# Causal masks change engines in an eight-core two-attention transformer kernel on Trainium2

## The chip, the cores and the metric

One Trainium2 chip, all 8 cores. Each core computes one batch row of 512 tokens by 128 features; the weights go to every core and nothing is exchanged. The metric is the device time of the slowest core in microseconds (us). The engines of a core are named as in the profile: PE (TensorE; PEld is its weight load), DVE (VectorE), ACT (ScalarE), POOL (GpSimd), SP (SyncE, which issues most DMAs).

## What is computed

Six residual blocks follow each other. The two attentions are what the change touches:

```python
# block 1 ("latent"): 16 heads of 64, keys and values from a 32-wide latent
attn = einsum('bqhd,bkhd->bhqk', q, k) / sqrt(64)
attn = softmax(where(mask, attn, neg_inf), axis=-1)       # mask: key <= query
y = einsum('bhqk,bkhd->bqhd', attn, v)
# block 4 ("decayed"): 16 heads of 8
att = softmax(where(causal, q @ k.T / sqrt(8), -inf))
att = att * decay_weight_matrix(T)                        # T = 512, after the softmax
y = att @ v

x = x + 0.5 * ffn(layernorm(x));   x = x + latent(layernorm(x))
x = x + 0.5 * ffn(layernorm(x));   x = x + 0.5 * fp4_ffn(layernorm(x))
x = x + decayed(layernorm(x));     x = x + 0.5 * fp4_ffn(layernorm(x))
```

## The kernel before

Every engine has its own instruction stream, written out by hand, and engines meet in semaphores (`s.nat`, `s.mx`, `s.ex` and so on, counted up once per piece of work). Both attentions run through the same functions: `att_tensor` (PE), `att_vector` (DVE), `att_scalar` (ACT), `att_gpsimd` (POOL) and `att_sync` or `att_sync_all` (SP), with `latent` telling the two apart. In the trace the latent attention stands at about 43 to 109 us, the decayed one at about 150 to 226 us.

The 16 heads are four groups of four. A group is ten units, five for each pair of heads; a unit is one bank of 512 PSUM columns. So there are 40 units in each attention. Scores are computed twice:

- `natural(n)` computes scores with queries on the partitions (L424), into banks 0 and 1 in turn. DVE's `top(n)` takes each row's maximum from them. A unit is one piece of 512 columns (unit 0 and 2 of five), two pieces of 128 and 384 (1 and 3), or two of 256 (4); `NAT_PIECES` has the table. `natural(n)` waits until `top(n-2)` is done.
- `main(n)` computes the transposed scores, keys on the partitions, with the negated maxima as extra rows of the product, so that the maximum is already subtracted (L448). It runs 11 steps behind `natural` in the latent attention and 13 behind in the decayed one. A mask of -1e30 on the diagonal blocks is added by one more product, `mask_k` times a bf16 identity (L458). ACT then takes the exponential into `probs` (L696, L699).

Before the change the mask of the natural scores is applied by DVE: each piece is a custom instruction (L786) that adds the bf16 tile `mask_q` (512 columns wide, the forbidden part in its last 128) and takes the maximum in one pass. A second instruction, the read of its accumulator, brings the result to `nmax`, and a one-element memset (L781) stands ahead of each unit.

After five units `split_top` splits the pair's maxima into a high part (L799, a cast) and a low part (L801, a subtraction), both 128x8 in SBUF; POOL and ACT have no part in that. PE's `maxima(pair)`, six steps after the pair began, turns them by four transposes (L432), ACT copies the 4x512 result to `mrow` (L678), and one DMA carries it to the rows of `stack` or `qpair` that the main product reads (`att_sync_maxima`, L996).

Row sums of the softmax are products with a selector (`sums`, L463). In the latent attention POOL first adds the tiles of groups 0, 1 and 2 together in three instructions (`sum_tiles`: 128x1536, 128x1024, 128x512; L935, L938, L941), and PE sums the result (`sums_of_tiles`); for group 3 PE sums all tiles itself, beginning with the key block that is done first, at the step ahead of the last main product (`sums(NG - 1, KEY_ORDER[0])`). `values` is the product with the values (L522), in the order of key blocks 0, 1, 3, 2. In the decayed attention POOL and DVE multiply `probs` by the decay (L910); the values wait for that. `warm` (L198) issues products whose result nobody reads.

## Time and profile before

| | us |
|---|---|
| three runs | 261.03, 261.49, 261.83 |
| median | 261.49 |
| the profiled execution, its own time | 261.24 |
| its slowest core (core 5), first to last instruction | 259.5 |
| the other cores | 255.1 to 258.1 |

| engine, core 5 | busy us | share of the span |
|---|---|---|
| PE | 220.9 | 85% |
| DVE | 183.7 | 71% |
| POOL | 113.2 | 44% |
| ACT | 99.3 | 38% |

The profile has one execution, on its slowest core. A busy share is an average over stages whose limits differ, so the argument is made from the timeline of each engine in each attention, from the chain of waits (the work that ended last, followed backwards), and from the clock that TensorE was granted in a stretch: 1.00 is 2.4 GHz, 0.50 is 1.2 GHz. Durations of matmuls are modelled and overlap; where the step from one to the next matters, the difference of two starts is taken.

### The profile page before, as it was taken

The numbers are of one execution on the slowest core, as the hardware profiler recorded it, in microseconds if no ns is written. First come the engines' busy times: TensorE is split into PE (matmuls) and PEld (weight loads), VectorE is DVE, ScalarE is ACT, GpSimd is POOL, SyncE is SP. The second block draws the span as 40 slices with busy tenths as digits, with TensorE's granted clock in tenths as the row PEclk, the third lists the DMA queues.
The fourth block names the chain that finished last, engine by engine and source line by source line (L and its number), as shares of the span: only waits on it lengthen the run. The fifth ranks groups of instructions, "written<-read, shape, count | busy, mean of one in ns | idle before, by whom it ended". The sixth has DMA issues, their size and how long they took to land.

```text
span 259.5 us, 5102 instructions; the slowest of 8 cores (255.1 to 259.5 us)
## 1 busy us (share of the span) xinstructions
PE 220.9 (85%) x1933; PEld 166.5 (64%) x1933; DVE 183.7 (71%) x662; ACT 99.3 (38%) x193; POOL 113.2 (44%) x116
## 2 busy tenths in 40 slices
PE   7579567989989989979885789989899999997765
PEld 6369425866655657969665757656566566985654
DVE  0445892599887781537899626999988918688990
ACT  2122210328565753037221334565455464302111
POOL 2274799500739380033344204437745374033530
PEclk9859855599999999999999999999999999999997
DMA  5970049342700000030000018000000000000001
GB/s 130 224 215 10 1 68 129 47 77 51 122 6 1 4 1 3 3 38 5 1 0 0 3 39 203 3 2 5 4 3 3 4 1 3 3 0 0 3 0 40
DMA packets 8840, 9.43 MB, mean 36 GB/s; under 512 B 1872, under 2 KB 6032, under 8 KB 8784
## 3 DMA queue, kind: packets, MB, share of 16 engines
q1 hardware_dynamic: 7328, 7.80, 15.7%
q10 hardware_dynamic: 1488, 1.31, 2.1%
q8 instruction: 15, 0.25, 0.4%
q14 instruction: 9, 0.07, 0.1%
HBM read 3.74 MB, written 0.26 MB: 15 GB/s over the span
## 4 chain that ended last, share of the span: by engine, by line
DVE 47%; PE 23%; issue 19%; POOL 5%; DMA 3%; ACT 2%; SPq 0%; POOLq 0%; ACTq 0%; DVEq 0%
DVE bank L786 7%; DVE nmax L786 5%; PE bank L522 4%; DVE arena L910 3%; PE bank L448 3%; DMA x<-in_x 3%; PE bank L463 3%; DVE mm L801 3%; DVE arena L1159 3%; DVE arena L1161 2%; POOL rstd L229 2%; DVE nrm L236 2%; PE bank L648 2%; DVE mm L799 2%; DVE arena L1129 2%
## 5 line engine op out<-in xcount | busy, mean ns | idle before, releaser
L786 DVE CUSTOM_DVE_ANT_0 bank<-bank,mask_q 128x512 f32<-128x512 f32 (+3 forms) x128 | 59.6, 514 | 16.6 <-issue 16.1
L699 ACT ACTIVATE probs<-bank 128x512 f32<-128x512 f32 x64 | 37.6, 596 | 31.7 <-PE bank L458 31.1
L198 PEld LDWEIGHTS bank<-ident 128*128 128x128 f32 x326 | 45.1, 207 | 5.2 <-issue 2.1
L198 PE MATMUL bank<-ident 128*128 128x128 f32 x326 | 46.6, 291 | 1.6 <-POOL ident L1391 1.6
L910 POOL TENSOR_TENSOR arena<-probs,decay 128x384 f32<-128x384 f32 (+1 forms) x20 | 28.4, 1443 | 23.2 <-ACT probs L696 15.9
L229 POOL TENSOR_TENSOR rstd<-ve,half_neg 128x2 f32<-128x2 f32 x12 | 8.4, 701 | 47.3 <-DVE ve L222 47.3
L424 PE MATMUL bank<-kst,stack 96*128 96x512 f32 (+3 forms) x64 | 22.3, 412 | 2.9 <-DMA stack<-qpair 1.8
L935 POOL TENSOR_TENSOR arena<-probs 128x1536 f32<-128x1536 f32 x3 | 10.4, 3463 | 25.6 <-ACT probs L696 25.6
L424 PE MATMUL bank<-stack,qpair 96*128 96x512 f32 (+3 forms) x64 | 20.7, 384 | 0.9 <-DVE nmax L786 0.2
L458 PE MATMUL bank<-mask_k,ident_b 128*128 128x256 bf16 (+1 forms) x80 | 21.0, 263 | 0.0
L786 DVE DVE_READ_ACCUMULATOR2_ANT nmax<- 128x1 f32 x128 | 17.8, 139 | 0.0
L258 ACT ACTIVATE nT<-bank 128x256 f32<-128x256 f32 x12 | 4.6, 384 | 34.0 <-PE bank L252 33.9
L424 PEld LDWEIGHTS bank<-kst,stack 96*128 96x128 f32 x64 | 11.3, 207 | 9.0 <-DVE nmax L786 4.2
L1197 POOL TENSOR_TENSOR arena<-arena 128x128 f32<-128x128 f32 (+3 forms) x8 | 6.4, 794 | 23.8 <-DVE arena L1151 23.8
L448 PE MATMUL bank<-qpair,stack 100*128 100x384 f32 (+5 forms) x64 | 16.7, 329 | 0.0
L448 PE MATMUL bank<-stack,kst 98*128 98x384 f32 (+2 forms) x64 | 16.4, 324 | 0.0
L236 DVE TENSOR_SCALAR nrm<-x,mv,rstd 128x128 f32<-128x128 f32 x24 | 9.7, 446 | 8.7 <-POOL rstd L229 8.6
L910 DVE TENSOR_TENSOR arena<-probs,decay 128x384 f32<-128x384 f32 x18 | 10.8, 658 | 6.3 <-ACT probs L699 6.3
L463 PE MATMUL bank<-probs,dsel 128*32 128x128 f32 x424 | 14.8, 275 | 0.0
L424 PEld LDWEIGHTS bank<-stack,qpair 96*128 96x128 f32 x64 | 10.2, 189 | 6.7 <-DVE nmax L786 4.1
L458 PEld LDWEIGHTS bank<-mask_k,ident_b 128*128 128x128 bf16 x80 | 7.8, 97 | 8.6 <-issue 5.9
L274 PE MATMUL bank<-nT,w 128*128 128x256 f32 x32 | 10.6, 497 | 2.8 <-DMA b<-in_L_ffn_b 2.3
(159 smaller groups left out, 442.3 us busy)
## 6 DMA issues: line engine op xcount, KB each, us to landing
stack<-qpair SPq DMA_DIRECT2D x12, 256.0 KB, 4.8
decay<-in_decay SPq DMA_DIRECT2D x1, 640.0 KB
kst<-split SPq DMA_DIRECT2D x3, 192.0 KB, 3.2
qpair<-split SPq DMA_DIRECT2D x3, 192.0 KB, 3.8
probs<-in_L_attn_Wq ACTq DMA_DIRECT2D x1, 512.0 KB, 5.3
w<-in_L_ffn_W SPq DMA_DIRECT2D x2, 256.0 KB, 8.8
probs<-in_L_attn_Wout ACTq DMA_DIRECT2D x2, 256.0 KB, 10.7
x<-in_x SPq DMA_DIRECT2D x2, 128.0 KB, 6.9
```

Source lines behind the costliest of these rows:

```text
L198: pe.matmul(k.bank[bank][:, 0:P], k.ident[:, :], k.ident[:, :], start=True, stop=True)
L229: pool.tensor_tensor(k.rstd[:, half_of(a)], k.ve[:, half_of(a)], k.half_neg[:, half_of(a)], ALU.pow).then_inc(s.rstd, 1)
L236: last = dve.tensor_scalar(k.nrm[:, t, :], k.x[:, t, :], k.mv[:, t, 0:1], k.rstd[:, t:t + 1], ALU.subtract, ALU.mult)
L274: last = pe.matmul(out, k.w1[:, c * P:(c + 1) * P], k.nT[:, cols_of(a)], start=True, stop=True)
L424: last = pe.matmul(out[:, c:c + w], queries(ROWS, g, j, i * P, P), keys(ROWS, g, j, 0, w), start=True, stop=True)
L448: pe.matmul(out[:, c:c + w], keys(key_rows, g, head, j * P, P), queries(key_rows, g, head, j * P, w), start=(h, j, c) == MAIN_PIECES[u % 5 ...
L458: last = pe.matmul(diagonal, k.ident_b[:, :], mask, start=False, stop=True)
L463: return pe.matmul(k.bank[5][h * 32:(h + 1) * 32, 0:P], k.dsel[:, t * NG + g, :], src, start=first, stop=last)
L699: act.activation(k.probs[:, g % 2, head, PCOL[j]:PCOL[j] + 512], src[:, :], ACT.Exp)\
L786: last = dve.tensor_tensor_reduce(src[:, c:c + w], src[:, c:c + w], k.mask_q[:, L - w:], -1.0, -NEG, ALU.add, ALU.min, k.nmax[:, g % 2, i, ...
L910: last = eng.tensor_tensor(k.pdec[:, g % 2, h, c0:c1], k.probs[:, g % 2, h, c0:c1], k.decay[:, c0:c1], ALU.mult)
L935: pool.tensor_tensor(out, p[:, :, P:L], p[:, :, PCOL[1]:PCOL[1] + 3 * P], ALU.add)\
```

## The change

1. The natural scores' mask moves to PE, in both attentions: behind the pieces of each unit, `natural` adds one product of `mask_q` (now 128x128) and the identity on the one or two diagonal blocks. DVE's `top` is then a plain maximum of PSUM, negated; the two pieces of 256 columns go in one instruction. The memsets are gone.
2. The latent attention's transposed scores are no longer masked on PE. POOL sets the forbidden part of the exponentials to zero (`mask_keys_after`: four selections of 128x2x128 for each pair of heads, 32 in all), and row sums and values wait for that (`s.mk`). POOL's `sum_tiles(g)` stands behind the eight selections of its group, and ahead of those of the next.
3. `split_top` is gone. PE turns the unsplit maxima of a pair by one transpose to 8x128, ACT copies them (the high part), and DVE subtracts from the bank what ACT wrote (`low_maxima`, 8x128), one unit later. Two DMAs carry a pair's rows instead of one.
4. `VALUES_AFTER` of the latent attention goes from 2 to 3: the values come one step later.

```diff
-VALUES_AFTER = (2, 5)
+VALUES_AFTER = (3, 5)
+PAIR_KEYS_DONE = (2, 4, 5, 4)
...
         for h, i, c in pieces:
             j = 2 * (u // 5) + h
             w = (i + 1) * P
-            last = pe.matmul(out[:, c:c + w], queries(ROWS, g, j, i * P, P),
-                             keys(ROWS, g, j, 0, w), start=True, stop=True)
-        last.then_inc(s.nat, 1)
+            pe.matmul(out[:, c:c + w], queries(ROWS, g, j, i * P, P), keys(ROWS, g, j, 0, w),
+                      start=(h, i, c) == pieces[0], stop=False)
+        forbid(out, [c + i * P for _, i, c in pieces], k.mask_q).then_inc(s.nat, 1)
...
+    def forbid(out, diagonals, mask):
+        first = diagonals[0]
+        if len(diagonals) == 1:
+            where, what = out[:, first:first + P], mask[:, :]
+        else:
+            step = diagonals[1] - first
+            where = out[:, :].rearrange("p (n c) -> p n c", c=P)[:, first // P::step // P, :]
+            what = mask[:, :].unsqueeze(1).to_broadcast([P, 2, P])
+        return pe.matmul(where, k.ident_b[:, :], what, start=False, stop=True)
...
     def maxima(pair):
-        out = take((s.mr, pair + 1))
-        pe.wait_ge(s.nm, 2 * pair + 2)
-        for t in range(T):
-            last = pe.transpose(out[0:PAIR_ROWS, t * P:(t + 1) * P], k.mm[:, pair % 2, t, :],
-                                k.ident[:, :])
-        last.then_inc(s.mt, 1)
+        out = take((s.ml, pair + 1))
+        g, h = divmod(2 * pair, G)
+        pe.wait_ge(s.mx, PAIR_UNITS * (pair + 1))
+        pe.transpose(out[0:2 * T, 0:P], k.nmax[:, g % 2, h:h + 2, :].rearrange("p h t -> p (h t)"),
+                     k.ident[:, :]).then_inc(s.mt, 1)
...
+        if latent:
+            last.then_inc(s.main, 1)
+            return
+        forbid(out, [c for _, _, c in MAIN_PIECES[u % 5]], k.mask_k).then_inc(s.main, 1)
...
     def sums(g, j):
-        pe.wait_ge(s.ex, UNITS * g + KEYS_DONE[j])
+        if latent:
+            keys_masked(g, j)
+        else:
+            pe.wait_ge(s.ex, UNITS * g + KEYS_DONE[j])
...
-        act.activation(k.mrow[:, pair % 2, :], bank[0:PAIR_ROWS, :], ACT.Copy).then_inc(s.mr, 1)
+        act.activation(k.mrow[:, 0, pair % 2, :], bank[0:2 * T, 0:P], ACT.Copy).then_inc(s.mr, 1)
...
-        dve.memset(k.gate_dve[:, 1 + u:2 + u], 0.0)
...
-            last = dve.tensor_tensor_reduce(
-                src[:, c:c + w], src[:, c:c + w], k.mask_q[:, L - w:], -1.0, -NEG,
-                ALU.add, ALU.min, k.nmax[:, g % 2, i, j + h:j + h + 1])
+                last = dve.tensor_reduce(k.nmax[:, g % 2, j + h, i:i + 1], src[:, c:c + (i + 1) * P],
+                                         AX, ALU.max, negate=True)
...
-        dve.tensor_copy(hi.bitcast(F32R), top).then_inc(s.nm, 1)
-        dve.wait_ge(s.nm, 2 * pair + 1)
-        dve.tensor_tensor(lo, top, hi, ALU.subtract).then_inc(s.nm, 1)
+    def low_maxima(pair):
+        bank = spare.take()
+        dve.wait_ge(s.mr, pair + 1)
+        wait(dve, s.mst[pair % 2], 32 * (pair // 2))
+        dve.tensor_tensor(k.mrow[:, 1, pair % 2, :], bank[0:2 * T, 0:P],
+                          k.mrow[:, 0, pair % 2, :].bitcast(F32), ALU.subtract).then_inc(s.ml, 1)
...
+    def mask_keys_after(g, pair):
+        for j in KEY_ORDER:
+            diagonal = k.probs[:, g % 2, 2 * pair:2 * pair + 2, PCOL[j]:PCOL[j] + P]
+            pool.wait_ge(s.ex, UNITS * g + PAIR_UNITS * pair + PAIR_KEYS_DONE[j])
+            pool.affine_select(out=diagonal, in_=diagonal, compare_op=ALU.is_ge, fill=0.0, base=0,
+                               pattern=[[0, 2], [1, P]], channel_multiplier=-1).then_inc(s.mk, 1)
...
-        pool.wait_ge(s.ex, UNITS * (g + 1))
+        pool.wait_ge(s.mk, 2 * T * (g + 1))
...
-        for g in range(NG - 1):
-            sum_tiles(g)
+        for g in range(NG):
+            for pair in range(2):
+                mask_keys_after(g, pair)
+            if g < NG - 1:
+                sum_tiles(g)
...
-    sp.wait_ge(s.mr, pair + 1)
-    sp.dma_start(rows.bitcast(F32), k.mrow[:, pair % 2, :].bitcast(F32)).then_inc(s.mst[pair % 2], 16)
+    for r, ready in enumerate((s.mr, s.ml)):
+        sp.wait_ge(ready, pair + 1)
+        sp.dma_start(rows[r].bitcast(F32), k.mrow[:, r, pair % 2, :].bitcast(F32))\
+          .then_inc(s.mst[pair % 2], 16)
```

What this makes of the streams is seen best at three places. First, DVE in the latent attention, at the end of the first pair of heads and the start of the second, before (`ISA` is the custom instruction or the read of its accumulator):

```order
L781 MEMSET gate_dve 128x1 [waits l1_nat]
L786 ISA bank0,nmax<-bank0,mask_q 128x256
L786 ISA nmax 128x1
L786 ISA bank0,nmax<-bank0,mask_q 128x256
L786 ISA nmax 128x1
L799 CAST mm<-nmax 128x4x2 [waits l1_mx]
L801 TENSOR_TENSOR mm<-nmax,mm 128x4x2 [waits l1_nm]
L781 MEMSET gate_dve 128x1 [waits l1_nat]
L786 ISA bank1,nmax<-bank1,mask_q 128x512
```

And DVE around the first pair's low maxima after the change:

```order
L824 TENSOR_TENSOR qpair<-bank6,qpair 128x512 [waits l1_qst0,l1_qh]
L807 TENSOR_REDUCE nmax<-bank0 128x1 [waits l1_nat]
L807 TENSOR_REDUCE nmax<-bank0 128x1
L802 TENSOR_REDUCE nmax<-bank1 128x1 [waits l1_nat]
L816 TENSOR_TENSOR mrow<-bank7,mrow 8x128 [waits l1_mr]
```

The split of the maxima no longer stands between two pairs; in its place DVE waits, one unit into the next pair and later, for ACT's copy. Second, POOL in the latent attention, before, from the last instruction on the fourth block's weights (L1469):

```order
L1469 TENSOR_TENSOR arena<-arena 128x1120 [waits w4q]
L935 TENSOR_TENSOR arena<-probs 128x1536 [waits l1_ex]
L938 TENSOR_TENSOR arena<-arena,probs 128x4x256 [waits l1_ps]
L941 TENSOR_TENSOR arena<-arena,probs 128x4x128 [waits l1_ps]
L935 TENSOR_TENSOR arena<-probs 128x1536 [waits l1_ex]
```

The same place after:

```order
L1497 TENSOR_TENSOR arena<-arena 128x1120 [waits w4q]
L950 AFFINE_SELECT probs<-probs 128x2x128 [waits l1_ex] x8
L958 TENSOR_TENSOR arena<-probs 128x1536 [waits l1_mk]
L961 TENSOR_TENSOR arena<-arena,probs 128x4x256 [waits l1_ps]
L964 TENSOR_TENSOR arena<-arena,probs 128x4x128 [waits l1_ps]
L950 AFFINE_SELECT probs<-probs 128x2x128 [waits l1_ex] x8
```

Eight selections now stand ahead of each group's sum, and eight more (group 3's) behind the last. Third, PE in the decayed attention where the transpose of the second pair's maxima and the first main products stand. Before, from the natural product of unit 11:

```order
L424 MATMUL bank1<-stack,qpair 128x128 [waits l4_mx]
L424 MATMUL bank1<-stack,qpair 128x384
L432 MATMUL bank6<-ident,mm 4x128 [waits l4_nm,l4_v]
L432 MATMUL bank6<-ident,mm 4x128 x3
```

After, from the same product to the first main product and its mask:

```order
L427 MATMUL bank1<-stack,qpair 128x128 [waits l4_mx]
L427 MATMUL bank1<-stack,qpair 128x384
L440 MATMUL bank1<-mask_q,ident_b 128x2x128
L446 MATMUL bank6<-ident,nmax 8x128 [waits l4_mx,l4_v]
L199 MATMUL bank3<-ident 128x128
L427 MATMUL bank0<-stack,qpair 128x512 [waits l4_mx]
L440 MATMUL bank0<-mask_q,ident_b 128x128
L199 MATMUL bank3<-ident 128x128
L427 MATMUL bank1<-stack,qpair 128x128 [waits l4_mx]
L427 MATMUL bank1<-stack,qpair 128x384
L440 MATMUL bank1<-mask_q,ident_b 128x2x128
L462 MATMUL bank2<-qpair,stack 128x512 [waits l4_mst0]
```

A mask product follows each unit of natural scores, and three of four transposes are gone; here the main products keep their mask too.

## Rows read from the trace of the kernel before

**Rows 1.** Spans of the cores: the slowest one.

```profile
core 5: 259.5 us, clock 0.934
```

**Rows 2.** Chain of waits, shares by line, 44 to 108 us and 153 to 226.

```profile
by line: issue 23.5%; DVE bank L786 10.1%; PE bank L522 9.9%; PE bank L463 8.4%; PE bank L424 7.5%; PE bank L448 7.4%; DVE nmax L786 7.3%; PE bank L648 4.6%; DVE mm L799 3.9%; DVE rparts L881 3.9%; DVE rhigh L879 3.1%; PE bank L458 3.0%; PE
...
by line: issue 28.7%; DVE bank L786 14.3%; DVE arena L910 10.1%; DVE nmax L786 9.9%; DVE mm L801 8.2%; PE bank L522 5.3%; DVE mm L799 4.3%; PE bank L648 3.8%; PE bank L448 3.5%; PE bank L637 2.6%; PE bank L463 2.0%; ACT probs L699 1.5%; DVE
```

**Rows 3.** Timeline of DVE: start, us, engine, line, operation [idle before].

```profile
56.75 0.69 DVE L786 CUSTOM_DVE_ANT_0 bank<-bank,mask_q 128x512 f32<-128x512 f32 x1
...
60.98 0.69 DVE L786 CUSTOM_DVE_ANT_0 bank<-bank,mask_q 128x512 f32<-128x512 f32 x1
...
90.67 1.99 DVE L879 CAST rhigh<-rden 128x128 fp32r<-128x128 f32 x1
...
158.06 0.69 DVE L786 CUSTOM_DVE_ANT_0 bank<-bank,mask_q 128x512 f32<-128x512 f32 x1 [4.09 <-issue]
...
176.59 1.75 DVE L801 TENSOR_TENSOR mm<-nmax,mm 128x8 f32<-128x8 f32 x1
```

**Rows 4.** Groups by line and shape: count | busy us, mean ns | idle before.

```profile
L801 DVE TENSOR_TENSOR mm<-nmax,mm 128x8 f32<-128x8 f32 x16 | 7.3, 456 | 0.5
...
L799 DVE CAST mm<-nmax 128x8 fp32r<-128x8 f32 x16 | 6.5, 407 | 0.5
...
L1129 DVE TENSOR_REDUCE arena<-arena 128x22 f32<-128x352 f32 x8 | 3.7, 504 | 0.0
...
L1129 DVE TENSOR_REDUCE arena<-nrm 128x8 f32<-128x128 f32 x8 | 1.9, 281 | 0.1
```

**Rows 5.** Timeline of POOL.

```profile
20.54 0.29 POOL L1414 TENSOR_SCALAR_AFFINE_SELECT ident_b<-ident_b 128x128 bf16<-128x128 bf16 x1
...
25.34 0.98 POOL L1432 TENSOR_SCALAR_AFFINE_SELECT dsel<-dsel 128x256 f32<-128x256 f32 x2
...
66.29 3.47 POOL L935 TENSOR_TENSOR arena<-probs 128x1536 f32<-128x1536 f32 x1 [17.37 <-ACT probs L696]
...
72.28 1.29 POOL L941 TENSOR_TENSOR arena<-arena,probs 128x512 f32<-128x512 f32 x1
```

**Rows 6.** Timeline of PE, latent attention.

```profile
58.71 0.40 PE L448 MATMUL bank<-stack,kst 98*128 98x384 f32 x2
58.95 0.28 PE L458 MATMUL bank<-mask_k,ident_b 128*128 128x256 bf16 x1
58.99 0.48 PE L424 MATMUL bank<-kst,stack 96*128 96x256 f32 x2
59.31 0.40 PE L448 MATMUL bank<-stack,kst 98*128 98x384 f32 x2
...
72.58 0.60 PE L432 MATMUL bank<-ident,mm 128*4 128x128 f32 x4 [0.66 <-DVE mm L801]
...
95.31 1.08 PE L637 MATMUL bank<-rparts,bsel 128*128 128x128 f32 x8 [0.86 <-DVE rparts L881]
...
98.22 1.08 PE L463 MATMUL bank<-probs,dsel 128*32 128x128 f32 x32
```

**Rows 7.** Stretches: width, busy us of PE, PEld, DVE, ACT, POOL, then PEclk.

```profile
251.00:252.00 1.00, 0.00 (x0) 0.00 (x0) 0.97 (x2) 0.00 (x0) 0.92 (x2) 1.00 0.00 0
...
253.00:254.00 1.00, 1.00 (x6) 0.80 (x4) 0.00 (x0) 0.31 (x2) 0.00 (x0) 0.50 0.10 32
...
256.00:257.00 1.00, 0.77 (x6) 0.58 (x5) 0.19 (x1) 0.00 (x0) 0.00 (x0) 0.92 0.00 0
```

**Rows 8.** Timeline of ACT, decayed attention.

```profile
160.76 3.79 ACT L717 ACTIVATE stack<-kst,hmask 96x512 fp32r<-96x512 f32 x6 [3.73 <-DMA kst<-split]
```

**Rows 9.** Timeline of PE, decayed attention.

```profile
168.19 0.56 PE L424 MATMUL bank<-stack,qpair 96*128 96x128 f32 x2
...
200.27 0.85 PE L522 MATMUL bank<-arena,v 128*32 128x384 f32 x8 [0.58 <-DVE arena L910]
...
203.25 0.50 PE L448 MATMUL bank<-qpair,stack 104*128 104x384 f32 x2
```

More of the change, by code:

```diff
@@ L447, in main @@
             key_rows = ROWS + 2 if latent else ROWS + PAIR_ROWS * (1 + u // PAIR_UNITS)
-            pe.matmul(out[:, c:c + w], keys(key_rows, g, head, j * P, P),
-                      queries(key_rows, g, head, j * P, w),
-                      start=(h, j, c) == MAIN_PIECES[u % 5][0], stop=False)
-        first, more = MAIN_PIECES[u % 5][0][2], len(MAIN_PIECES[u % 5])
-        step = MAIN_PIECES[u % 5][-1][2] - first
-        if more == 1:
-            diagonal, mask = out[:, first:first + P], k.mask_k[:, :]
-        else:
-            diagonal = out[:, :].rearrange("p (n c) -> p n c", c=P)[:, first // P::step // P, :]
-            mask = k.mask_k[:, :].unsqueeze(1).to_broadcast([P, 2, P])
-        last = pe.matmul(diagonal, k.ident_b[:, :], mask, start=False, stop=True)
-        last.then_inc(s.main, 1)
+            last = pe.matmul(out[:, c:c + w], keys(key_rows, g, head, j * P, P),
+                             queries(key_rows, g, head, j * P, w),
+                             start=(h, j, c) == pieces[0], stop=latent and (h, j, c) == pieces[-1])
+        if latent:
+            last.then_inc(s.main, 1)
+            return
+        forbid(out, [c for _, _, c in MAIN_PIECES[u % 5]], k.mask_k).then_inc(s.main, 1)
     def row_sum(g, h, t, src, first, last):
@@ L847, in att_vector @@
             project(g)
-        if maxima_at(n - 1) is not None:
-            spare.take()
+        pair = maxima_at(n - 1)
+        if pair is not None:
+            low_maxima(pair)
         if not latent:
@@ L971, in rows @@
         heads = slice(2 * pair, 2 * pair + 2)
-        att_sync_maxima(sp, k, s, pair, k.stack[ROWS:ROWS + 2, heads, :])
+        att_sync_maxima(sp, k, s, pair, [k.stack[ROWS + r:ROWS + r + 1, heads, :] for r in range(2)])
     for g in range(2):
@@ L1016, in att_sync_all @@
         r = ROWS + PAIR_ROWS * (pair % 2)
-        att_sync_maxima(sp, k, s, pair, k.qpair[r:r + PAIR_ROWS, pair // 2, :])
+        att_sync_maxima(sp, k, s, pair, [k.qpair[r + 2 * low:r + 2 * low + 2, pair // 2, :]
+                                         for low in range(2)])
 def unit_x(a):
@@ L1416, in selectors @@
                     .then_inc(picked, 1)
-                last = k.mask_q[:, L - P:]
-                pool.affine_select(out=last, in_=last, compare_op=ALU.is_ge,
+                pool.affine_select(out=k.mask_q[:, :], in_=k.mask_q[:, :], compare_op=ALU.is_ge,
                                    fill=NEG, base=0, pattern=[[-1, P]], channel_multiplier=1)\
```

48 lines of the change are left out of this document (25 added, 23 removed).

## The prediction

> **What bounds the kernel now.** I read the spans first: core 5 is the slowest [rows 1], and the profiled execution takes 261.24 us, 1.74 more than that span and 0.25 under the median of 261.49. All sums below are made on core 5's timeline; I assume the 1.74 stays.
>
> Then the chain of waits in the two attentions, since nothing else changes [rows 2]. In the decayed one it runs through DVE nearly throughout: the custom maxima (L786), the decay (L910) and the split of the maxima (L799, L801: 12.5% of 73 us). In the latent one DVE leads only until about 72 us; from there PE leads, with one stretch of DVE's L879 and L881.
>
> Two things in DVE's timeline matter. A pair of heads costs it 4.23 us (60.98 - 56.75). And some tiny instructions are very long: L801, 128x8, takes 1.75 us once, and L879, 128x128, takes 1.99 [rows 3]; the means of L799 and L801 are 0.41 and 0.46 us [rows 4], where an undisturbed one takes 0.17. In the timeline each long one stands while POOL works, and ends with a POOL instruction. They all read SBUF only. DVE's maxima, which read PSUM, show nothing of this.
>
> **DVE's side.** Removed for each pair: 8 custom instructions with their reads, 5 memsets, L799 and L801. Added: 7 plain maxima and one 8x128 subtraction. The nearest row for a maximum is L1129: 504 ns for 352 elements, 281 for 128, so 1.0 ns an element, and 0.67 us for 512 [rows 4]. As neighbours overlap by some 0.07, the seven take about 3.2 us, the subtraction 0.2: 3.4 instead of 4.23, and 3.7 with handovers. The stalls are what L799 and L801 take above 0.17 each: 16 x (0.407 - 0.17) + 16 x (0.456 - 0.17) = 8.4 us over both attentions, and by the timeline 2.1 of it in the latent one. They go entirely if the new subtraction, which reads PSUM, isn't held; if it is, half stays. I take none.
>
> The Trainium skill (VectorE: DVE Perf Modes, the section on the TRN2 errata) charges a fixed 120 cycles for an instruction from PSUM against 58 from SBUF, where my price comes from an SBUF row. By it seven maxima over 2560 columns would be (7 x 120 + 2560) / 0.96 = 3.5 us, an estimate; the sum below would barely move, as PE and POOL set the pace. No row here has a plain maximum from PSUM.
>
> **Latent attention: the start.** Until 51 us the clock is 0.50 and PE sets the pace. Five masks (1024 columns) at 1.2 GHz cost about 0.9 us. The next three pairs give it back on DVE (0.5 each, but SP's queue waits with the copies of the third group's queries behind the low row's DMA, and the third pair is held by a projection). So the exponential of group 0's last unit ends within 0.6 us of where it ended before, near 66.2. Then one selection: POOL starts its first sum at 66.4, before 66.29 [rows 5].
>
> **Latent attention: POOL.** One group's sum takes 72.28 + 1.29 - 66.29 = 7.3 us [rows 5]. From 66.4 on POOL's queue is never empty: sum 0, eight selections, sum 1, eight, sum 2, and five of group 3, after which PE may begin `sums` for group 3. That is 3 x 7.3 plus 21 selections. A selection of 2x128 isn't in the trace. The bounds are 0.29 us for 128x128 and 0.98 / 2 = 0.49 for 256 elements in sixteen rows of 16 [rows 5]. I take 0.44, nearer the upper end since the element count is the same. POOL is there at 66.4 + 21.9 + 9.2 = 97.5 (94.4 to 98.6).
>
> PE began these sums at 98.22 [rows 6]. Before that it waited 0.66 and 0.86 us for DVE, which goes, and saves three transposes of four in four pairs, 1.3 us: it would arrive at 95.2. The mask products only move from main to natural here. So PE comes 2.3 us too early and waits (3 to 4 if a maximum that it waited for elsewhere comes sooner); its last part starts at 97.6, **0.6 us earlier than before**. The two behind it: the last main's selection (0.44) is hidden under 2 us of sums and values.
>
> The wait has a second price, the clock. At 250.5 to 252.7 us PE stands idle for 2.2 us, and from 253 on the granted clock is 0.50; it is back in the slice 256:257 (0.92) [rows 7]. What follows 97.6 is 10 us of dense PE work that sets the end. A stretch of 3.3 us at half clock costs 1.7. So **latent: -0.6 + 1.7 = +1.1 us**; without the fall -0.6; at worst (selections 0.49, 7 us at half clock, as at 44 to 51) +4.
>
> **Decayed attention.** The first low row waits for ACT's copy, and ACT is at its mask copies until 160.76 + 3.79 = 164.55 [rows 8]. DVE begins at 158.06 as before [rows 3], has eight units of 0.66 ahead of `low_maxima(0)`, reaches it at 163.4 and stands until ACT's copy ends near 164.8, 1.4 us, with the maxima of unit 8 behind it. This uses up what the first pairs gain: unit 13, at 168.19 before, starts 0.3 us earlier.
>
> Units 13 to 39 took 203.25 - 168.19 = 35.1 us [rows 9]. PE's own work there: 27 steps of natural, main and mask at 0.60 each when they follow each other directly (59.31 - 58.71, rows 6) and about 0.76 before another operation, 0.70 on average, is 18.9; five sets of transposes at 0.44 are 2.2; 160 products of row sums at 1.0 us for 32 are 5.2; six blocks of values, the like of the 0.78 us one at 200.27, are 4.0. Sum 30.3; 4.8 us it waited for DVE. After: a mask more for each step. Its columns are 128 or 256, 0.05 to 0.11 us; 58.99 - 58.95 shows that the next product comes at once. I take 0.10 with handover, 2.7 us (1.8 to 6.2, the upper end from 0.23 us, a whole mask product unhidden). Transposes -1.6. PE still waits twice for DVE's decays (0.84 and 0.58 before), and 0.5 elsewhere. 31.4 + 1.9 = 33.3: gain 1.8. In the last part PE saves its wait for L801 (0.6) and 0.3 of transposes: 0.8. **Decayed: -0.3 - 1.8 - 0.8 = -2.9 us** (-4.5 to +0.3).
>
> Elsewhere nothing is worth a term: a shorter memset of `mask_q` lies ahead of a wait of POOL of 3.1 us.
>
> **Forecast.** 1.1 - 2.9 = -1.8 us: 259.4 for the profiled execution, **259.7** against the median, faster by 0.7%.
>
> **Rivals.**
> A, slower: POOL's queue and the cold clock. The mechanism is the one above with other sizes. POOL's 21 selections at 0.49 end 1 us later, the first sum starts 0.6 later, and the half clock lasts 5 to 7 us instead of 3.3 (2.5 to 3.5 us): latent +3 to +4.5. It decides from +2.9 on, where it takes all of the decayed gain. 262.0 to 264. For it: POOL has no slack once the first sum starts. Against: PE's idle time is only just as long as the one in rows 7.
>
> B, PE eats the gain in the decayed attention: the mask products cost 0.2 each or more; that gain falls to 0 to 1, total 261.0 to 262.5. For it: PE is busy in nearly all of that stretch. Against: the main masks show a step of 0.04.
>
> C, cheap selections: at 0.29 to 0.35 POOL arrives at 94.4 to 95.7, PE hardly waits and the clock doesn't fall: latent -2.5 to -3, total 255.6 to 256.1. For it: the 128x128 row. Against: the row of the same size.
>
> D, the clock holds through a wait of about 2 us, all else as forecast: 258.0. For it: rows 7 have one idle stretch of this length, and one case doesn't fix what the next does. Against: that one fell.
>
> That the masks don't move isn't possible: the order of instructions shows them moved. That the new subtraction is held by POOL as L801 is (it has one SBUF operand): +1 to +2 in both attentions, inside B. The Trainium skill (GPSIMD Engine Reference, the table of its properties) names as contending with GpSimd DVE instructions in a two-port mode or with two SBUF inputs. By that rule neither the maxima nor the subtraction is held, and the sum stays as above; rows 3 agree for L801 (1.75 us, two SBUF inputs) and L879 (1.99 us, a cast in SBUF).
>
> **How the numbers follow.** Chances: forecast 0.38, A 0.20, B 0.14, C 0.10, D 0.18. About 0.3%, 0.8 us, is what a measurement of this kernel can tell from no change. Faster by more (under 260.7): the forecast with most of its own spread, C and D: 0.60. Same: 0.16, the upper side of the forecast and the lower of B. Slower: A and most of B: 0.24. The range 256.0 to 263.2 leaves out part of C and the worst of A.
>
> **What would show it.** L799 and L801 gone and no 8x128 subtraction above 0.4 us; the maxima of 512 columns at 0.6 to 0.7 us; POOL without a gap from 66 to 100 us and selections of 0.4 to 0.5 us; PE idle by 1.5 to 4 us just ahead of group 3's first sums, and a granted clock of 0.50 after it; ACT's first `mrow` copy at 164.5, with DVE idle ahead of it; PE and no longer DVE on the chain between 168 and 203. The forecast is wrong if POOL shows gaps in that stretch, if the clock falls at no place or twice, or if the decayed attention is not shorter.

## The result and the profile after

The changed kernel takes 264.22 us (median of 20 runs, 261.81 to 271.1), the kernel before beside it 261.62. The ratio is **1.0097 (1.0072 to 1.0123)**: slower by 1%, where the prediction had faster by 0.7%, and outside its range. The profiled execution of after took 261.81 us, the fastest of the 20. Medians are over all executions; ratios leave out those in which half of the chip, or all of it, ran slower at a lower clock.

Slowest core and chain of waits (the work that ended last, followed backwards) of after, for 44 to 112 us (latent attention) and 153 to 226 us (decayed):

```profile
core 2: 260.1 us, clock 0.908
...
by line: PE bank L427 18.6%; PE bank L462 15.9%; PE bank L538 14.2%; PE bank L472 9.1%; PE bank L440 6.3%; DMA stack<-mrow 6.1%; PE bank L664 4.3%; PE bank L199 3.7%; DVE rparts L896 3.6%; PE bank L653 2.8%; issue 2.7%; PE bank L563 2.2%; D
...
by line: PE bank L427 13.1%; PE bank L462 12.7%; PE bank L538 11.1%; DVE arena L925 9.4%; PE bank L472 9.2%; PE bank L440 8.5%; SPq L1039 5.5%; ACT stack L733 5.2%; DMA kst<-split 4.2%; issue 2.8%; PE bank L199 2.7%; PE bank L653 2.6%; DVE 
```

DVE has left the head of both chains [rows 2 had it there], and a transfer stands in the latent one that was not in before: `stack<-mrow`, 6.1% of 68 us, 4.1 us. The mean granted clock is 0.908 where it was 0.934 [rows 1].

Measured from the first natural product to the end of the last output product (mean of the cores), the decayed attention takes 65.6 us instead of 69.1, **3.6 less; 2.9 were predicted**. The latent attention takes 69.8 instead of 65.3, **4.5 more; 1.1 were predicted**. The stretch between them is 0.7 longer; no run explains that. Together this is 1.7 (the mean span goes from 256.9 to 258.6); the other 0.9 between the two medians is not in this fast execution. Of the miss, 3.4 us lie in the latent attention. Its parts, in us; the landmarks are PE's first natural product, its first, third and eighth transposition of maxima, its first product with `rparts` (the reciprocals of the first half) and the end of the output product:

| kernel | to 1st transp. | 1st to 3rd | 3rd to 8th | to `rparts` | to the end |
|---|---|---|---|---|---|
| before | 8.7 | 9.4 | 27.9 | 5.7 | 13.7 |
| after | 9.6 | 10.7 | 29.2 | 6.1 | 14.3 |

Where it begins: SyncE's queue, before (core 5) and after (core 2).

```profile
53.59 0.72 SPq L996 DMA_DIRECT2D stack<-mrow  x1
54.36 1.20 SPq L961 DMA_DIRECT2D stack<-qpair  x2
58.46 0.65 SPq L996 DMA_DIRECT2D stack<-mrow  x1
```

```profile
51.43 2.35 SPq L1024 DMA_DIRECT2D stack<-mrow  x2
53.83 1.27 SPq L987 DMA_DIRECT2D stack<-qpair  x2
56.24 1.42 SPq L1024 DMA_DIRECT2D stack<-mrow  x2
```

Before, the copies of the third group's queries (`stack<-qpair`, 256 KB each) were issued 0.77 us after the first pair's rows, and the second pair's rows 4.10 after the copies. Now SyncE waits for the low row between the two DMAs of pair 0; the copies come 2.40 us after the first row, and the next rows 2.41 after the copies, while these are still being moved: the second copy landed at 60.12. The second pair's low row, issued at 56.98, is there at 61.16, 4.2 us later; before, its rows were issued at 58.46 and PE used them at 61.42 without a wait, 3.0 at most. PE and the clock (columns of the stretches: width; busy us of PE, PEld, DVE, ACT, POOL; granted clock; DMA share; GB/s), core 2 of after:

```profile
58.97 0.45 PE L427 MATMUL bank<-kst,stack 96*128 96x128 f32 x2
59.26 0.28 PE L440 MATMUL bank<-mask_q,ident_b 128*128 128x256 bf16 x1
61.16 0.50 PE L462 MATMUL bank<-stack,kst 98*128 98x512 f32 x1 [1.62 <-DMA stack<-mrow]
61.49 0.27 PE L446 MATMUL bank<-ident,nmax 128*8 128x128 f32 x1
61.52 0.47 PE L427 MATMUL bank<-kst,stack 96*128 96x512 f32 x1
```

```profile
55.00:60.00 5.00, 4.54 (x26) 2.91 (x25) 4.24 (x10) 3.70 (x7) 1.36 (x4) 1.00 0.95 151
60.00:65.00 5.00, 3.84 (x18) 3.03 (x18) 3.13 (x8) 2.31 (x5) 0.65 (x2) 0.75 0.11 13
65.00:70.00 5.00, 5.00 (x21) 3.27 (x24) 3.08 (x7) 2.63 (x6) 4.23 (x4) 0.50 0.69 106
70.00:75.00 5.00, 5.00 (x31) 2.53 (x23) 1.54 (x3) 1.28 (x3) 4.84 (x6) 0.73 0.25 53
```

The DMA engines are at 0.95 from 55 to 60. PE's first transposed product of the second pair waits 1.6 us for its rows, and from 62.5 to 73 PE runs at 1.2 GHz although its own work is dense again. This happens on all eight cores (half clock from 62 to 64 until 70 to 74) and on none in before, where the clock stays at 1.00 from 52 us on. In that state PE has 21 matmuls in 5 us; before, on core 5, it has 37:

```profile
65.00:70.00 5.00, 5.00 (x37) 2.98 (x39) 3.97 (x24) 3.31 (x7) 3.63 (x2) 1.00 0.86 144
```

The end of the latent attention, PE and DVE of core 2 after:

```profile
97.35 1.08 PE L653 MATMUL bank<-rparts,bsel 128*128 128x128 f32 x8 [1.55 <-DVE rparts L896]
98.27 0.44 PE L462 MATMUL bank<-stack,kst 98*128 98x512 f32 x1
...
100.53 1.95 PE L472 MATMUL bank<-probs,dsel 128*32 128x128 f32 x32
```

```profile
93.79 0.91 DVE L894 CAST rhigh<-rden 128x128 fp32r<-128x128 f32 x1
94.74 2.46 DVE L896 SCALAR_TENSOR_TENSOR rparts<-rhigh,minus_low,rden 128x128 fp32r<-128x128 f32 x1
```

The last row sums (L472, 100.53) start without a wait, 0.3 us after the fifth selection of the last group has ended; on four other cores it is 0.07. PE's wait for `rparts`, 0.86 in [rows 6], did not go but grew to 1.55, and on four cores the clock falls a second time behind it. POOL, and DVE's new instructions:

```profile
91.15 3.46 POOL L958 TENSOR_TENSOR arena<-probs 128x1536 f32<-128x1536 f32 x1
94.70 2.36 POOL L961 TENSOR_TENSOR arena<-arena,probs 128x1024 f32<-128x1024 f32 x1
97.14 1.27 POOL L964 TENSOR_TENSOR arena<-arena,probs 128x512 f32<-128x512 f32 x1
98.36 1.85 POOL L950 TENSOR_SCALAR_AFFINE_SELECT probs<-probs 128x256 f32<-128x256 f32 x5
```

```profile
L950 POOL TENSOR_SCALAR_AFFINE_SELECT probs<-probs 128x256 f32<-128x256 f32 x32 | 12.3, 408 | 22.2 <-ACT probs L715 17.7 <-ACT probs L712 4.4
```

```profile
L802 DVE TENSOR_REDUCE nmax<-bank 128x1 f32<-128x512 f32 x32 | 22.0, 688 | 14.5 <-PE bank L440 13.9
...
L816 DVE TENSOR_TENSOR mrow<-bank,mrow 8x128 fp32r<-8x128 f32 x16 | 4.3, 271 | 3.8 <-ACT mrow L694 3.8
```

```profile
170.41 0.73 DVE L807 TENSOR_REDUCE nmax<-bank 128x1 f32<-128x128 f32 x2
171.07 1.49 DVE L802 TENSOR_REDUCE nmax<-bank 128x2 f32<-128x512 f32 x2
172.56 0.76 DVE L807 TENSOR_REDUCE nmax<-bank 128x1 f32<-128x128 f32 x2
173.23 0.69 DVE L802 TENSOR_REDUCE nmax<-bank 128x1 f32<-128x512 f32 x1
173.84 0.27 DVE L816 TENSOR_TENSOR mrow<-bank,mrow 8x128 fp32r<-8x128 f32 x1
```

A selection takes 408 ns (five in a row step by 0.37). Of the 22.2 us that GpSimd stood idle ahead of them, 15.8 lie before its first sum; between that and the third sum it waits 3.5 us for exponentials, 0.2 to 1.5 at a time.

What sets `rparts` is GpSimd. DVE's cast (L894) ends at 94.70, 0.08 us behind the end of GpSimd's L958, and L896 at 97.20, 0.15 behind that of L961; these two distances are the same within 0.02 us on all eight cores of before, after, e3, e7 and e8. In before this third sum started 0.52 us ahead of the eighth transposition of maxima, now 0.08 ahead of it: a selection (0.41) stands between the last exponential and the sum. That is the 0.4 us by which `rparts` comes later (5.7 to 6.1 in the table); without selections (e3 and e8 below) it comes after 5.6 and 5.7 us.

### The profile page after: what moved, and what is told of

It reads as the page before. It is cut to its first block, busy times and chain, and to the rows that moved or that the text cites. A ratio compares the mean times of both kernels' runs of the same rounds, so it can differ in the third digit from the quotient of the medians.

```text
span 260.1 us, 4894 instructions; the slowest of 8 cores (257.1 to 260.1 us)
## 1 busy us (share of the span) xinstructions
PE 223.9 (86%) x1925; PEld 168.6 (65%) x1925; DVE 168.1 (65%) x422; ACT 93.7 (36%) x193; POOL 125.8 (48%) x148
## 4 chain that ended last, share of the span: by engine, by line
PE 45%; DVE 30%; DMA 8%; issue 5%; POOL 5%; ACT 4%; SPq 2%; POOLq 0%; ACTq 0%; DVEq 0%
PE bank L427 9%; PE bank L462 8%; PE bank L538 7%; PE bank L472 5%; PE bank L440 4%; DMA x<-in_x 3%; DVE arena L925 3%; DVE arena L1189 3%; PE bank L199 2%; DVE arena L1191 2%; POOL rstd L230 2%; DVE nrm L237 2%; PE bank L664 2%; DVE arena L1159 2%; DVE arena L1170 2%
## 5 line engine op out<-in xcount | busy, mean ns | idle before, releaser
L802 DVE TENSOR_REDUCE nmax<-bank 128x1 f32<-128x512 f32 (+1 forms) x48 | 32.9, 688 | 21.1 <-PE bank L440 20.5
L807 DVE TENSOR_REDUCE nmax<-bank 128x1 f32<-128x128 f32 x64 | 24.1, 419 | 9.6 <-PE bank L440 9.4
L950 POOL TENSOR_SCALAR_AFFINE_SELECT probs<-probs 128x256 f32<-128x256 f32 x32 | 12.3, 408 | 22.2 <-ACT probs L715 17.7
L462 PE MATMUL bank<-stack,kst 98*128 98x384 f32 (+2 forms) x64 | 21.3, 403 | 2.0 <-DMA stack<-mrow 1.6
L440 PE MATMUL bank<-mask_q,ident_b 128*128 128x256 bf16 (+1 forms) x80 | 22.6, 283 | 0.0
L462 PE MATMUL bank<-qpair,stack 100*128 100x384 f32 (+5 forms) x64 | 18.9, 363 | 0.0
L427 PEld LDWEIGHTS bank<-kst,stack 96*128 96x128 f32 x64 | 12.8, 230 | 8.2 <-issue 3.5
L925 DVE TENSOR_TENSOR arena<-probs,decay 128x384 f32<-128x384 f32 x18 | 12.5, 753 | 5.9 <-ACT probs L715 5.9
L462 PEld LDWEIGHTS bank<-stack,kst 98*128 98x128 f32 x64 | 12.3, 226 | 5.4 <-DMA stack<-mrow 2.4
L472 PE MATMUL bank<-probs,dsel 128*32 128x128 f32 x424 | 15.8, 288 | 0.0
L440 PEld LDWEIGHTS bank<-mask_q,ident_b 128*128 128x128 bf16 x80 | 8.3, 104 | 10.1 <-issue 5.4
```

Source lines behind the costliest of these rows:

```text
L427: pe.matmul(out[:, c:c + w], queries(ROWS, g, j, i * P, P), keys(ROWS, g, j, 0, w), start=(h, i, c) == pieces[0], stop=False)
L440: return pe.matmul(where, k.ident_b[:, :], what, start=False, stop=True)
L462: last = pe.matmul(out[:, c:c + w], keys(key_rows, g, head, j * P, P), queries(key_rows, g, head, j * P, w), start=(h, j, c) == pieces[0], ...
L472: return pe.matmul(k.bank[5][h * 32:(h + 1) * 32, 0:P], k.dsel[:, t * NG + g, :], src, start=first, stop=last)
L802: last = dve.tensor_reduce(k.nmax[:, g % 2, j + pieces[0][0]:j + pieces[-1][0] + 1, pieces[0][1]], src[:, 0:len(pieces) * w].rearrange("p ...
L807: last = dve.tensor_reduce(k.nmax[:, g % 2, j + h, i:i + 1], src[:, c:c + (i + 1) * P], AX, ALU.max, negate=True)
```

## Experiments

Theory T: the latent loss begins with the rows' wait and the clock behind it. Rivals: S, GpSimd's selections set the pace; M, the natural masks on PE do. All times are medians against the kernel before on the same chip (260.97 to 261.27 us).

**e4: latent attention as before, decayed as changed.** All functions of before for the first attention.

```
-            att_tensor(pe, k, S[1], True)
+            att_tensor_b(pe, k, S[1], True)
```

> The latent attention with all functions of the kernel before (custom maxima, split, four transposes, one DMA of rows, its mask on TensorE, values two steps after the main products), the decayed attention with those of the changed kernel. Theory: the two attentions' shares add up. By the traces the decayed one gains 3.6 us (69.2 to 65.6) and the latent one loses 4.7; this kernel has the gain alone: 258.0 us, ratio 0.986 to the kernel before. Rival (the decayed attention's gain needs something of the latent part, or the clock falls there when the latent part ends elsewhere): above 260.

Measured: **257.42 us, 0.9855 (0.982 to 0.9889)**; latent 65.4, decayed 65.4 us. The two attentions can be told apart, and this kernel is faster than both.

**e2: filler ahead of the wait.**

```
+            if latent and n == 5:
+                warm(pe, k, 5, 12)
             pe.wait_ge(s.mst[u // PAIR_UNITS], 32 * (g + 1))
```

> The changed kernel with 12 products that nobody reads (128 columns each, into bank 5, which is free there) on TensorE ahead of the main product that waits for pair 1's rows. The DMA and its wait are as they were, only TensorE isn't idle in it. Theory (the clock is the price, not the wait): the granted clock stays 1.00 from 52 us to the end of the latent attention's middle, the 10 us at 0.50 go, and the time falls by 3 to 5 us, to 259.5 to 261.5. Rival (the wait itself, or the selections, cost the time): within 0.8 us of the changed kernel, 264.

Measured: 263.30, 1.0086, 1.8 us above the expected range. The clock stays at 1.00 after 62, and five pairs take 26.4 us instead of 29.2, so the fall costs 2.8 us there. The filler itself costs 0.8 ahead of it, and at the end the clocks of all eight cores now fall to 0.50 after the wait for `rparts` (+0.8). Most of what is won is given back: latent 68.8.

**e3: no selections.** Both masks are PE's in the latent attention.

```
-                    mask_keys_after(g, pair)
```

> The changed kernel with the latent attention's transposed mask back on TensorE and none of GpSimd's 32 selections; sums and values wait for the exponentials again. Natural masks on TensorE, plain maxima and the two rows' DMAs stay, so TensorE has both masks in the latent attention. Theory (late DMA and clock first, GpSimd second): the fall of the clock near 62 us stays, since nothing of the rows' path is changed; the end of the latent attention no longer waits for GpSimd, the gain is 0.5 to 2.5 us less the masks' own 3 us of TensorE: between -1 and +2 us against the changed kernel. Rival (the selections are the whole loss): 4 to 5 us faster, 259.5.

Measured: 263.18, 1.0089; latent 68.9. PE has 40 mask products more than in after, and this attention is still 0.9 us shorter. The wait for `rparts` is 0.7 us, and PE's part ahead of it 5.6 instead of 6.1, the size of before. But on seven cores PE still waits 1.3 to 1.4 us for the second pair's rows, and on these the clock still falls at 61 to 65, for 3.5 us. S alone is not it.

**e1: copies ahead of the rows.**

```
-    rows(0)
     high2(0)
     high2(2 * LD)
-    rows(1)
+    rows(0)
     low2()
-    rows(2)
+    rows(1)
     high3(0)
     high3(2 * LD)
-    rows(3)
     low3()
+    rows(2)
+    rows(3)
```

> The changed kernel; in the latent attention only the order of SyncE's DMAs differs: the copies of group 2's and group 3's queries (high and low) are issued as soon as they are ready, ahead of the maxima rows of pair 0 and of pair 2. Theory (a late DMA stops TensorE once, and the clock falls for it): in the trace of the changed kernel SyncE waits from 51.4 to 53.8 us for the low row with the copies behind it, the rows of pair 1 land behind the copies, and TensorE waits 1.6 us for them at 59.5 us, after which the granted clock is 0.50 for some 10 us. Without the wait at unit 5's main product the clock holds, and the latent attention shortens from 69.8 to about 65 us: 4 to 5 us off the whole, near 259.5. Rival (GpSimd's queue of selections sets the latent attention's end): the stall goes but the end moves by 1 us at most, 263 us. A second rival, that the wait only moves to the main product of unit 0 or to the natural product of unit 20: then a wait of 1 to 2 us stands there and the clock falls all the same.

Measured: 269.61, 1.033 (1.0293 to 1.0366). Now each set of rows that is behind a pair of copies is waited for, on core 1 2.5 us for pair 0 and 3.8 us for pair 2, and the clock falls three times. The expectation missed by its sign, and the run shows the mechanism at full size: rows issued behind copies land behind them.

**e5: rows first**, the mirror image.

```
     rows(0)
+    rows(1)
     high2(0)
     high2(2 * LD)
-    rows(1)
     low2()
     rows(2)
+    rows(3)
     high3(0)
     high3(2 * LD)
-    rows(3)
     low3()
```

> The changed kernel with SyncE's queue of the latent attention in another order: the rows of maxima of the first two pairs are issued ahead of the copies of the third group's queries, those of the third and fourth pair ahead of the fourth group's. Theory T (the loss of 4.6 us in the latent attention begins where the second pair's rows land late: the low row's wait lets SyncE issue the third group's copies at 53.0 instead of 51.2, the rows issued at 55.4 and 56.2 land behind these copies, TensorE's first transposed product of the second pair waits 1.7 us to 60.4 and the granted clock is 0.50 for the 10 us after it): the wait is gone, the product starts about 17.8 us after the first natural product instead of 19.9, the clock stays at 1.00 from 52 to 95, and the latent attention takes 66.5 to 67.5 us instead of 69.7; 261 us (260 to 262). Rival S (GpSimd's selections set the pace) and rival M (the natural masks on TensorE in the attention's start): the queue's order changes nothing, 264 us. It costs if the third group's queries, issued 2.5 us later, become what TensorE waits for.

Measured: 267.09, 1.0202 (1.0154 to 1.0249). The rows' wait is gone (8.8 us from first to third transposition), but now the copies are late. PE on core 2:

```profile
66.66 0.51 PE L427 MATMUL bank<-kst,stack 96*128 96x512 f32 x1 [3.29 <-DMA stack<-qpair]
```

T's place was right and its cure wrong: the queue has two deadlines about 3 us apart. On this core PE came to the second pair's rows at 60.2 and to the copies at 63.4, and the first copies were issued at 58.5.

**e9: one copy on either side of the rows.**

```
     high2(0)
-    high2(2 * LD)
     rows(1)
+    high2(2 * LD)
     low2()
```

> The changed kernel, but in SyncE's queue of the latent attention one of a group's two copies of query rows 0 to 31 and 64 to 95 stands ahead of the second pair's rows of maxima and the other behind them (before, in the change, both stood ahead; in the run with the rows first, both behind, and the third group's queries came 3.3 us late). Theory T (the rows of the second pair land late because they are issued behind both copies, which the wait for the low row has put off): with half of the copies in front the rows land 1 to 2 us earlier and TensorE waits 0 to 0.7 us for them; the other copy lands by the time when the third group's first natural product comes, or up to 1 us late. Latent attention 66 to 67.8 us, 261 to 262.8 us. Rival: what is taken from one of the two waits comes back in full at the other, 264 us.

Measured: 262.77, 1.0059 (1.003 to 1.0089), latent 68.8. The wait for rows is gone, that for the copy is 1.32 us on core 3. Behind it the clock falls at 64 on two cores for 7 us; on the six others it is at 0.50 for 7 us from 92 to 95 on, so that the last part takes 16.1 us instead of 14.3. The time lies in the expected range, the latent length a microsecond above its.

**e6: no wait for the low row.** The high row is sent twice, so the low row is left out of the scores.

```
+        sp.wait_ge(s.mr, pair + 1)
+        for r in range(2):
+            sp.dma_start(k.stack[ROWS + r:ROWS + r + 1, heads, :].bitcast(F32),
+                         k.mrow[:, 0, pair % 2, :].bitcast(F32)).then_inc(s.mst[pair % 2], 16)
```

> The changed kernel, but in the latent attention both rows of a pair are sent as soon as the high row is there (the second row is the high row again, so the scores are wrong by it); VectorE still computes the low row. The queue's order and the number of DMAs stay. Theory T: SyncE no longer stands still for the low row, the copies are issued 1.1 us earlier, the second row of the second pair 0.1 to 0.7 us earlier, and the transposed product of the second pair starts 1 to 1.8 us earlier, with no wait over 0.7 us; the clock stays at 1.00 or falls only briefly; the latent attention 67.0 to 68.5 us; 261.5 to 263 us. Rivals S and M: no change, 264 us.

Measured: 262.58, 1.0023 (0.9989 to 1.0057). Core 0:

```profile
52.96 1.49 SPq L1000 DMA_DIRECT2D stack<-mrow  x2
54.49 1.27 SPq L987 DMA_DIRECT2D stack<-qpair  x2
57.77 1.42 SPq L1000 DMA_DIRECT2D stack<-mrow  x2
```

```profile
60.94 0.51 PE L462 MATMUL bank<-stack,kst 98*128 98x512 f32 x1
```

The copies stand 1.53 us behind the first row, the next rows 3.28 behind the copies; PE doesn't wait, the clock holds until 91, and the latent attention takes 66.6 us, less than expected. **The low row's wait is worth 3.2 of the 4.5 us**: 1.6 up to the third transposition and 2.8 in the five pairs behind it, of which the end gives back 1.2, as the clock now falls there on all eight cores. By the two ratios the whole kernel gains 1.9. What stays against before, +1.3, is the start (+0.9), 0.4 ahead of `rparts` and 1.9 behind it, less 1.9 gained in the middle.

**e12: the low row sent by ScalarE**, with the whole computation; SyncE sends only the high one.

```
+        if latent and maxima_at(n - 1) is not None:
+            low_row(maxima_at(n - 1))   # act.wait_ge(s.ml, ...); act.dma_start(...)
```

> The changed kernel with the whole computation, but in the latent attention ScalarE issues the low row's DMA (behind the exponentials of the next step), so that SyncE never waits for VectorE's subtraction and issues the third group's copies as early as before the change. Theory T: it does with correct scores what the run without the low row's wait did (66.6 us on the mean of the cores): the third transposition of maxima starts 18.6 us after the first natural product instead of 20.3, five more pairs take 26.4 us instead of 29.2 since the clock stays at 1.00; latent attention 66 to 67.5 us, 261.3 to 262.8 us in all. Rival Q: the gain of that run came from the row that was sent early, not from the copies, and a low row sent by ScalarE behind an exponential comes as late as in the change: 69 us or more, 264 us.

Measured: 269.22, 1.0335 (1.0283 to 1.0387), a miss. Core 5:

```profile
51.01 0.77 SPq L1007 DMA_DIRECT2D stack<-mrow  x1
51.82 1.21 SPq L995 DMA_DIRECT2D stack<-qpair  x2
```

```profile
52.69 1.10 ACTq L775 DMA_DIRECT2D stack<-mrow  x1
```

```profile
58.12 0.50 PE L462 MATMUL bank<-stack,kst 98*128 98x512 f32 x1 [3.35 <-DMA stack<-mrow]
```

The copies are early, as wanted, and now the low row of pair 0 is the one behind them: issued at 52.69, released at 58.12, 5.4 us for 4 KB, just after the second copy has landed (57.90). An own queue doesn't help. It is not SyncE's standing still that hurts, but a small transfer behind a large one. The same low row in the kernel of e8 (e13) took 265.91, 1.0196, where I had expected 255 to 257.3; PE waited 3.0 and 2.5 us for rows there (core 5).

**e7: only the masks exchanged**; against e4, in the latent attention:

```
-        last.then_inc(s.nat, 1)
+        forbid(out, [c + i * P for _, i, c in pieces], k.mask_q).then_inc(s.nat, 1)
-        last = pe.matmul(diagonal, k.ident_b[:, :], mask, start=False, stop=True)
         last.then_inc(s.main, 1)
-            att_gpsimd_b(pool, k, S[1], True)
+            att_gpsimd(pool, k, S[1], True)
```

> The masks trade places in the latent attention as in the change (natural masks on TensorE, plain maxima, GpSimd's selections, values after 3), but the rows of maxima are split, transposed and sent as before the change, with one DMA a pair. The decayed attention is the changed one. Theory T: nothing waits for rows, the latent attention takes 65 to 66.5 us, with the granted clock at 1.00 from 52 to 95; 257.5 to 259 us, like the kernel with the whole latent attention as before (257.4). Rival S: the selections hold the latent attention as in the change, 68 us or more, 260.5 us or more. My prediction had +1.1 us for this: 258.5.

Measured: 261.76, 0.9998 (0.9966 to 1.003); latent 68.9 where 65 to 66.5 were expected: rival S's side, not T's. Nothing waits for rows and the clock holds until 93; still 3.5 us are lost against before: 1.0 at the start, -0.4 to the third transposition, 0.9 in five more pairs, 0.4 ahead of `rparts` and 1.6 behind it, where the clock falls on all cores. So the exchange of masks alone costs 3.5 us here. The next run takes it apart.

**e14: only the selections**; as e7 (its values one step later too), but natural masks and maxima as before.

```
-        last = pe.matmul(diagonal, k.ident_b[:, :], mask, start=False, stop=True)
-            att_gpsimd_b(pool, k, S[1], True)
+            att_gpsimd(pool, k, S[1], True)
```

> In the latent attention only the transposed masks are changed: GpSimd selects, TensorE has no mask products there at all; natural masks, maxima and the rows' way are those of before. Decayed attention changed. The prediction's step on GpSimd's queue: 21 selections put off the last row sums, and the clock falls behind that wait: latent 64.5 to 66.5 us (65.3 before; TensorE saves 36 mask products at 0.04 us, 1.4 us, and loses 0.4 us at the wait for the row sums' parts and 1.4 us of clock behind it), 256.5 to 258.5 us. Rival: the selections are the large cost of the masks' exchange (the kernel with only the masks exchanged took 68.9 us), 68 us or more, 260 us or more.

Measured: 261.86, 1.0005 (0.9964 to 1.0046), latent 69.2, as its rival had it. Against e4 that is 3.8 us in this attention, 3.9 by the two ratios, for 32 selections in place of 40 mask products and the later values. The later values were never changed alone; e3 has them too, and there PE's parts at the end are near those of before. PE has less to do than ever, but the clock goes, on all cores at 62 to 64 and again behind 93. Core 0:

```profile
55.00:60.00 5.00, 4.97 (x28) 3.41 (x27) 4.91 (x26) 4.33 (x9) 1.56 (x4) 1.00 0.60 95
60.00:65.00 5.00, 4.17 (x19) 2.81 (x19) 4.93 (x28) 3.16 (x7) 1.93 (x6) 0.82 0.57 93
65.00:70.00 5.00, 5.00 (x20) 2.83 (x19) 2.02 (x10) 2.12 (x4) 4.92 (x2) 0.50 0.38 68
```

(The profiled execution, 263.46 us, was 1.6 above this kernel's median; its latent attention has the same length on all cores within 0.1 us.) My expectation missed mainly by the clock. Ahead of the fall PE waits for DVE's maxima 0.53, 0.24, 0.61 and 0.23 us; in before, on the same core, 0.56, 0.24 and 0.25, with mask products between. That their absence lets the clock fall is argued from this pair of runs, not shown apart.

**e8: only the way of the rows changed**; against after, in the latent attention:

```
-        forbid(out, [c + i * P for _, i, c in pieces], k.mask_q).then_inc(s.nat, 1)
+            last.then_inc(s.nat, 1)
-                mask_keys_after(g, pair)
```

> The counterpart: in the latent attention only the way of the rows is the changed one (one transposition of the maxima, ScalarE's high row, VectorE's low row, two DMAs a pair), while natural masks are in VectorE's custom maxima and the transposed masks on TensorE as before. The decayed attention is the changed one. Theory T: the low row's wait and the copies are in the rows' way as in the change, the second pair's product waits 1 us or more and the clock falls behind it; latent attention 67.5 to 70 us; 260 to 262.5 us. Rivals S and M: nothing but the masks matters, 257.4 us.

Measured: 260.29 (258.57 to 267.52 over six executions; no ratio was formed). PE waits 1.7 us for the second pair's rows, and behind it the clock falls on six cores, for 3.5 to 7 us. Yet the latent attention is at 66.5 (three cores began it at full clock; with the start of before it would be 67.2), since the step behind a transposition of maxima is 0.03 us (61.49 to 61.52 above) and was 0.36 and more. With one copy between (e10) the rows' wait turns into one of 1.2 us for the copy: latent 66.8, 260.46 us, 0.9969 (0.9945 to 0.9993), where 254.5 to 256.5 were expected.

**e11: decayed attention with only the way of the rows changed**, latent as before; against e4:

```
-        forbid(out, [c + i * P for _, i, c in pieces], k.mask_q).then_inc(s.nat, 1)
+        last.then_inc(s.nat, 1)
-            last = dve.tensor_reduce(
+            last = dve.tensor_tensor_reduce(
```

> The latent attention is that of before, as in the run that took 257.4 us. In the decayed attention only the way of the rows is the changed one; natural masks are VectorE's again, in its custom maxima (before 69.1 us, changed 65.4). Theory P (the prediction's: the decayed attention gains because VectorE's maxima get shorter and its split no longer waits for the selections of GpSimd): 67.5 us or more, 259.5 us or more. Theory R (it gains because the transpositions of the maxima leave TensorE: steps from pair to pair there were 0.4 us shorter where nothing waited): 65.5 to 66.5 us, 257 to 258.5 us; below 65.4 if the plain maxima are worth nothing and their 40 mask products cost TensorE time.

Measured: 259.50, 0.9937 (0.9912 to 0.9962), 2.1 us more than e4, and 66.6 us for this attention, between the two theories. But on cores 0 and 4 the clock holds and this attention takes 64.3 us, 1.1 less than with plain maxima; on five of the others the clock is at 0.50 for 7 to 14 us and it takes 66.6 to 69.0. Core 0, then core 6:

```profile
163.01 0.47 PE L428 MATMUL bank<-stack,qpair 96*128 96x512 f32 x1 [1.08 <-DVE nmax L803]
```

```profile
166.00 0.47 PE L428 MATMUL bank<-stack,qpair 96*128 96x512 f32 x1 [1.08 <-DVE nmax L803]
```

```profile
170.00:175.00 5.00, 5.00 (x22) 4.13 (x21) 3.66 (x20) 2.53 (x5) 1.96 (x2) 0.50 0.01 2
```

The same wait of 1.08 us, and one core falls and the other doesn't. In e4, with the mask products on PE, waits of 1.00 to 1.09 us stand at this place on all eight cores and the clock holds on all.

## Why the prediction was wrong

- **DVE's prices: right.** A pair's seven maxima take 173.84 - 170.41 = 3.43 us and the subtraction 0.27, 3.7 in all as forecast, with 688 ns for 512 columns against 0.67. The estimate from the Trainium skill's fixed term (VectorE: DVE Perf Modes, the section on the TRN2 errata) was 3.5 for the seven, and the trace agrees. The subtraction, with one SBUF input, is not held on the mean (271 ns); `rparts`, with two, is (2.46 us). By the rule that the Trainium skill gives for this contention (GPSIMD Engine Reference, the table of its properties) both had to be so, and the trace agrees.
- **The start: the price was right, the giving back wasn't.** The natural masks in the slow stretch cost 0.9, as forecast. "The next three pairs give it back on DVE (0.5 each, but SP's queue waits with the copies of the third group's queries behind the low row's DMA ...)": this is **the step that failed**. I named the wait and gave it no price of its own, and didn't ask what comes behind the copies. The second pair's rows do: 1.3 us are lost up to the third transposition instead of a gain, then comes the half clock. 3.2 us by e6; the clock behind the wait alone is 2.8 by e2.
- **The exchange of masks: mis-sized, and hidden.** Alone it costs 3.5 us (e7); the forecast had +1.1 for all of the latent attention. The start was as forecast; the 0.9 in the middle and the 2.0 at the end were not. On the other side the new way of the rows without its wait gained more than the 1.3 forecast for the transposes: e6 is 2.3 us shorter than e7. 3.5 - 2.3 + 3.2 is 4.4 of the 4.5 measured. That the forecast without the queue's term would have been close (66.6 against 65.3 + 1.1) is two errors that cancel.
- **POOL's queue: nearly full, but later.** From 66 to 98 it has 3.5 us of holes where none was forecast, waiting for exponentials that come late. The selection was well sized (0.44 forecast, 0.41 measured), and the first sum stands at 66.9 instead of 66.4. The five selections end at 100.2 and not at 97.5, and PE, which was to come 2.3 us too early for the last row sums, came later still, at 100.53.
- **The waits of 0.66 and 0.86 for DVE "go": half right.** The one for L801 went. The one for `rparts` became 1.55: DVE's last two instructions ahead of it end with GpSimd's, and a selection has put these off.
- **The clock: one fall forecast, at the end; on four cores two came, on the other four only the one at 62.** That one lasts 7 to 10 us, the one at the end 3.5.
- **Decayed attention: -3.6 against -2.9, by other shares.** ACT's late first copy held DVE 0.98 us (1.4 forecast). The way of the rows alone is worth 4.8 (e11, on the cores where the clock held), masks and plain maxima then cost 1.1; I had credited the shorter DVE with most of it. What the masks seem to buy is a clock that holds, which e11 loses on six cores; that this is by the masks is argued from e4 and e11, not shown apart.

Rival A had the side right (slower, 262 to 264, chance 0.20) and its +3 to +4.5 for the latent attention holds the measured 4.5, but by luck: its mechanism was a PE that waits for GpSimd's queue, and PE never did at the last row sums.

## What to carry to other kernels

When a change adds a wait in a DMA queue, price not only what stands behind it but what stands behind that: a few KB issued while 512 KB were under way took 4.2 and 5.4 us where 3.0 at most were needed before, on a queue of its own too, and moving either past the other only chose which deadline was missed. And where TensorE sets the pace, a wait of 1.6 us cost more through the clock (2.8 us) than by itself; work taken off TensorE was no gain where the clock then fell (e14, most cores of e11).

## What was unexpected in the hardware

- A wait of 1.6 us was followed by 7 to 10 us at 1.2 GHz under dense work, on all eight cores. At `rparts`, waits of 0.86 us left the clock alone everywhere in before; behind 1.55 us it fell on four of eight cores in after and on all eight in e2 and e6, behind 1.24 on all eight in e7, behind 0.74 on one core in e3. In the decayed attention it fell behind 1.08 to 1.14 us on six cores in e11, and behind 1.00 to 1.09 on none in e4.
- In e14 it fell behind waits of 0.61 us at most, when the mask products had left TensorE.
- 4 KB behind 512 KB, on another queue, needed 5.4 us (e12).
- The 128x128 cast ahead of `rparts` took 0.36 us in e3, 0.91 in after, 1.99 in before and 2.35 in e7, each time ending 0.08 us behind the GpSimd instruction beside it.
